# Second experts: gate function from the bank, limit behind it, routing weight on VectorE

**Profiler page.** One profiled execution on the slowest core, in us unless ns is written; L12 is line 12 of the kernel. 1 busy time (PEld: TensorE's weight loads), 2 busy tenths in 40 slices (PEclk: granted clock), 3 DMA queues, 4 the chain that ended last, 5 costly groups with the idle time before them and its releaser, 6 DMA issues.

```text
span 413.2 us, 6500 instructions; the slowest of 8 cores (406.6 to 413.2 us)
## 1 busy us (share of the span) xinstructions
PE 346.6 (84%) x2140; PEld 247.2 (60%) x2141; DVE 296.1 (72%) x692; ACT 269.8 (65%) x560; POOL 252.0 (61%) x294
## 2 busy tenths in 40 slices
PE   5878889999895788999999999998276777666996
PEld 5756656655563465566777777765044445445885
DVE  3789877777524798997586686666578884492896
ACT  2868877777522466898878878872248776543663
POOL 4566777664586344498888888865405443683153
PEclk9899999999997999999999999999869999899699
DMA  6540000000002002532332331110460000000000
GB/s 159 115 83 2 2 0 2 0 2 2 1 2 77 0 2 78 147 97 68 98 100 55 101 101 29 49 27 0 110 196 0 2 0 2 2 0 2 0 3 13
DMA packets 29026, 17.86 MB, mean 43 GB/s; under 512 B 3704, under 2 KB 27712, under 8 KB 28992
## 3 DMA queue, kind: packets, MB, share of 16 engines
q1 hardware_dynamic: 28848, 17.44, 16.1%
q10 hardware_dynamic: 144, 0.00, 0.0%
HBM read 17.30 MB, written 0.13 MB: 42 GB/s over the span
## 4 chain that ended last, share of the span: by engine, by line
PE 49%; DVE 19%; ACT 11%; issue 10%; POOL 8%; DMA 2%; SPq 0%; POOLq 0%; DVEq 0%; ACTq 0%
PE ps L278 9%; PE ps L280 8%; PE ps L279 8%; PE ps L1083 5%; PE ps L1056 3%; PE ps L1066 3%; POOL f_wl L217 2%; POOL a_prob L1902 2%; DMA a_prob<-in_L_attn_w_kv 2%; DVE f_val L2314 2%; ACT a_prob L739 2%; DVE ln_out L345 2%; ACT a_prob L1998 1%; DVE a_qz L1928 1%; DVE f_gate L2309 1%
## 5 line engine op out<-in xcount | busy, mean ns | idle before, releaser
L1606 POOL TENSOR_TENSOR f_hl<-f_hid,f_hh 128x1024 fp32r<-128x1024 f32 x19 | 54.1, 2846 | 12.3 <-ACT f_hh L1722 12.3
L1770 DVE TENSOR_TENSOR f_hl<-f_hid,f_hh 128x1024 fp32r<-128x1024 f32 x19 | 38.7, 2039 | 28.0 <-ACT f_hh L1722 28.0
L1601 POOL TENSOR_TENSOR f_wl<-f_raw,f_wh 128x1024 fp32r<-128x1024 f32 (+1 forms) x23 | 47.4, 2065 | 17.1 <-ACT f_wh L1715 15.9
L1749 ACT ACTIVATE f_act_h<-ps 128x512 f32<-128x512 f32 x80 | 47.0, 596 | 15.3 <-PE ps L280 15.1
L603 POOL TENSOR_SCALAR a_prob<-a_prob,a_rsum 128x130 f32<-128x130 f32 (+1 forms) x64 | 33.8, 545 | 24.9 <-DVE a_rsum L905 24.9
L1766 DVE TENSOR_TENSOR f_hid<-f_act_h,ps 128x1024 f32<-128x1024 f32 x40 | 46.8, 1209 | 0.4 <-PE ps L1649 0.4
L278 PE MATMUL ps<-f_xh,f_wh 128*128 128x512 f32 (+1 forms) x112 | 44.2, 394 | 1.0 <-ACT f_act_h L1749 0.9
L1722 ACT ACTIVATE f_hh<-f_hid 128x1024 fp32r<-128x1024 f32 x38 | 40.0, 1056 | 2.4 <-DVE f_hid L1766 2.4
L279 PE MATMUL ps<-f_xh,f_wl 128*128 128x512 f32 (+1 forms) x112 | 41.5, 371 | 0.0
L280 PE MATMUL ps<-f_xl,f_wh 128*128 128x512 f32 (+1 forms) x112 | 41.4, 370 | 0.0
L739 ACT ACTIVATE a_prob<-a_prob,a_nmax 128x130 f32<-128x130 f32 (+3 forms) x64 | 35.5, 558 | 6.5 <-DVE a_nmax L893 6.5
(11 more groups left out here) (360 smaller groups left out, 921.7 us busy)
## 6 DMA issues: line engine op xcount, KB each, us to landing
f_raw<-in_expert_gates SPq DMA_DIRECT2D x20, 256.0 KB, 3.2
f_raw<-in_expert_downs SPq DMA_DIRECT2D x20, 256.0 KB, 4.0
f_dense<-in_dense_pairs SPq DMA_DIRECT2D x4, 768.0 KB, 9.6
a_prob<-in_L_attn_w_kv SPq DMA_DIRECT2D x4, 256.0 KB, 7.9
a_prob<-in_L_attn_w_q SPq DMA_DIRECT2D x2, 256.0 KB, 6.4
a_prob<-in_L_attn_w_out SPq DMA_DIRECT2D x1, 512.0 KB, 5.3
x_resid<-in_x SPq DMA_DIRECT2D x2, 128.0 KB, 2.5
a_wqkv<-in_L_attn_w_qkv SPq DMA_DIRECT2D x1, 192.0 KB
```

The lines of the kernel that those rows point to most:

```text
L1601: pool.tensor_tensor(wl[n % WR][:, cols, :], raw[n % WR][:, cols, :], wh[n % WR][:, cols, :].bitcast(F32), ALU.subtract).then_inc(s["low_o ...
L1606: pool.tensor_tensor(hl[u % (R // 2)][:], hid[u % (R // 2)][:], hh[u % (R // 2)][:].bitcast(F32), ALU.subtract).then_inc(s["hl_odd"], 1)
L1749: act.activation(act_h[p % RA // 2][:, p % 2, :], k.bank(HB[p % len(HB)]), ACT.Silu).then_inc(s["act_done"], 1)
L1770: v.tensor_tensor(hl[u % (R // 2)][:], hid[u % (R // 2)][:], hh[u % (R // 2)][:].bitcast(F32), ALU.subtract).then_inc(s["hl_even"], 1)
```

**Timings so far.**

| what | value |
|---|---|
| time, median of 3 runs | 416.7 us (416.03 to 417.64) |
| the profiled execution, its own time | 414.44 us |
| its span (first to last instruction, slowest core) | 413.2 us |
| second experts: from the first hidden product to the last output product | 383.12 to 410.8 us |
| first combining product (TensorE, line 2246), and the hidden product behind it | start 389.50 and 389.70 us |
| last output products (line 2252, four), in the chain | start 410.07 us, 0.73 us |
| granted clock of TensorE, 382 to 387 / 387 to 392 / 392 to 407 us | 0.50 / 0.86 / 1.00 |
| busy in 397 to 402 us: TensorE, VectorE, ScalarE, GpSimd | 5.00, 4.89, 3.71, 2.79 us of 5 |
| GpSimd's multiply by the routing weight | 0.74 us each, 16 of them |

**Task.**

```python
def swiglu(x):
    g, v = (x[..., 0::2], x[..., 1::2])
    g = jnp.clip(g, None, LIMIT)          # 9.0
    v = jnp.clip(v, -LIMIT, LIMIT)
    return g * jax.nn.sigmoid(ALPHA * g) * (v + 1)   # 1.702
gate = xf @ gate_w
weights, sel = jax.lax.top_k(gate, k=TOP_K)          # 2 of 8
weights = jax.nn.softmax(weights, axis=-1)
h = jnp.einsum('ecd,td->tec', dense_1_w, xf) + dense_1_b[None]
h = swiglu(h)
y = jnp.einsum('edf,tef->ted', dense_2_w, h) + dense_2_b[None]
out = jnp.einsum('tkd,tk->td', jnp.take_along_axis(y, sel[:, :, None], axis=1), weights)
```

**Change tried.** ScalarE now takes Silu directly from the gate half in PSUM, with the bias (multiplied by 1.702 once, by GpSimd) added inside; the limit on the gate becomes a minimum with Silu's value at the limit, taken behind it. VectorE takes that minimum and multiplies by the routing weight straight from the combine's bank in one operation (`weigh`), clips the value (whose bias now has the 1 in it) and multiplies the two (`hid`). GpSimd does nothing per unit, and ScalarE no longer copies the routing weights. Both halves of a unit share one bank, four units deep, freed by one semaphore. The routing products stand one unit later (SPREAD 3), a combine waits for the weighing of the expert two before, and the second biases come behind the combine of w = SPREAD + 2.

```diff
--- before.py
+++ after.py
@@ -2144,11 +2144,13 @@
     dense, wh, wl = k.dense.raw, k.dense.high, k.dense.low
 
 
-    SPREAD, LAG = 2, 6
+    SPREAD, LAG = 3, 6
     R = 8
     TAKEN = -3.0e38
-    YB, GB, VB, CB, TB = 0, (1, 2), (3, 4), (5, 6), 7
+    YB, HB, CB, TB = 0, (1, 2, 3, 4), (5, 6), 7
+    DEPTH = len(HB)
     ALPHA, LIMIT = 1.702, 9.0
+    SILU_AT_LIMIT = ALPHA * LIMIT / (1.0 + math.exp(-ALPHA * LIMIT))
 
     with ExitStack() as ctx:
         def sb(name, shape, dt=F32):
@@ -2162,16 +2164,24 @@
         top, two = sb("top", [P, NQ, 8]), sb("two", [P, NQ, 8])
         tot, inv = (sb(n, [P, NQ]) for n in ("tot", "inv"))
         parts = sb("parts", [P, NQ, 3, NE1], BF16)
-        gate, val, sg, hid, hidw = ([sb(f"{n}{r}", [P, SQ]) for r in range(R)] for n in ("gate", "val", "sg", "hid", "hidw"))
-        ce = [sb(f"ce{e}", [P, SQ]) for e in range(NE1)]
-        names = ("w_split step zTr xh_ready xl_ready logits exp_in exp_out parts_ready ptr ct_out "
-                 "g_done v_done c_done g_out v_out c_out sig_out clipped h_done hid_done y_units y_all x_done")
+        val, sg, weighed, hidw = ([sb(f"{n}{r}", [P, SQ]) for r in range(R)] for n in ("val", "sg", "weighed", "hidw"))
+        gate_bias, value_bias = (sb(n, [P, UNITS]) for n in ("gate_bias", "value_bias"))
+        names = ("w_split step zTr xh_ready xl_ready logits exp_in exp_out parts_ready ptr ct_out ct32_out "
+                 "biases h_done c_done v_out sig_out clipped weighed_done hid_done y_units y_all x_done")
         s = {n: k.sem("f1_" + n) for n in names.split()}
         ps = k.ps
 
         def output_bank(t):
 
             return ps[:, (YB, TB)[t], 0:P]
+
+        def gate_bank(w):
+
+            return ps[:, HB[w % DEPTH], 0:SQ]
+
+        def value_bank(w):
+
+            return ps[:, HB[w % DEPTH], SQ:2 * SQ]
 
         def spread_at(w):
 
@@ -2189,18 +2199,9 @@
 
             @block.gpsimd
             def _(pool):
-                def weigh(w):
-                    e = w // FB
-                    pool.wait_ge(s["h_done"], w + 1)
-                    pool.wait_ge(s["c_out"], e + 1)
-                    if w >= R:
-
-                        pool.wait_ge(s["y_units"], w - R + 1)
-                    pool.tensor_tensor(hidw[w % R][:], hid[w % R][:], ce[e][:], ALU.mult).then_inc(s["hid_done"], 1)
-
                 layernorm_pool(k, pool, LN_EXPERTS1)
-                for w in range(UNITS):
-                    weigh(w)
+                pool.tensor_scalar(gate_bias[:], k.bias1[:, 0, :], ALPHA, None, ALU.mult)
+                pool.tensor_scalar(value_bias[:], k.bias1[:, 1, :], 1.0, None, ALU.add).then_inc(s["biases"], 1)
 
             @block.tensor
             def _(pe):
@@ -2218,31 +2219,34 @@
                 def hidden(w):
                     e, f = w // FB, w % FB
                     gate_at, value_at = slice(2 * f * P, (2 * f + 1) * P), slice((2 * f + 1) * P, (2 * f + 2) * P)
-                    if w >= 2:
-                        pe.wait_ge(s["g_out"], w - 1)
-                    split_product(pe, ps[:, GB[w % 2], 0:SQ], (wh[:, e, gate_at], wl[:, e, gate_at]), x).then_inc(s["g_done"], 1)
-                    if w >= 2:
-                        pe.wait_ge(s["v_out"], w - 1)
-                    split_product(pe, ps[:, VB[w % 2], 0:SQ], (wh[:, e, value_at], wl[:, e, value_at]), x).then_inc(s["v_done"], 1)
+                    if w >= DEPTH:
+                        pe.wait_ge(s["v_out"], w - DEPTH + 1)
+                    split_product(pe, gate_bank(w), (wh[:, e, gate_at], wl[:, e, gate_at]), x)
+                    split_product(pe, value_bank(w), (wh[:, e, value_at], wl[:, e, value_at]), x).then_inc(s["h_done"], 1)
 
                 def combine_parts():
 
                     pe.wait_ge(s["parts_ready"], 1)
                     for t in range(NQ):
                         pe.transpose(ps[0:ROWS, CB[0], :].bitcast(BF16)[:, t * P:(t + 1) * P],
-                                     parts[:, t, :, :].rearrange("p a e -> p (a e)"), k.ident_bf[:])
+                                     parts[:, t, :, :].rearrange("p a e -> p (a e)"), k.ident_bf[:]).then_inc(s["ptr"], 1)
                     for t in range(NQ):
                         last = pe.transpose(ps[0:NE1, CB[1], t * P:(t + 1) * P], comb[:, t, :], k.ident[:])
                     last.then_inc(s["ptr"], 1)
 
                 def second_biases():
-                    pe.wait_ge(s["ct_out"], 1)
+                    pe.wait_ge(s["ct32_out"], 1)
                     for t in range(NQ):
                         pe.matmul(output_bank(t), ct32[:, t * P:(t + 1) * P], k.bias2[:], start=True, stop=False, skip_group_check=True)
 
                 def combine(e):
+                    if e == 0:
+                        pe.wait_ge(s["ct_out"], 1)
+                    if e == 1:
+                        pe.wait_ge(s["ct32_out"], 1)
                     if e >= 2:
-                        pe.wait_ge(s["c_out"], e - 1)
+
+                        pe.wait_ge(s["weighed_done"], (e - 1) * FB)
                     pe.matmul(ps[:, CB[e % 2], 0:SQ], k.select1[:, e, :], ct[:], start=True, stop=True).then_inc(s["c_done"], 1)
 
                 def output(w):
@@ -2258,10 +2262,10 @@
                         hidden(w)
                     if w == SPREAD:
                         combine_parts()
-                    if w == SPREAD + 1:
-                        second_biases()
                     if spread_at(w) is not None:
                         combine(spread_at(w))
+                    if w == SPREAD + 2:
+                        second_biases()
                     if w >= LAG:
                         output(w - LAG)
 
@@ -2272,26 +2276,19 @@
                 act.wait_ge(s["exp_in"], 1)
                 act.activation(ex[:], ex[:], ACT.Exp).then_inc(s["exp_out"], 1)
 
-                def combine_out(e):
-                    act.wait_ge(s["c_done"], e + 1)
-                    act.activation(ce[e][:], ps[:, CB[e % 2], 0:SQ], ACT.Copy).then_inc(s["c_out"], 1)
-
                 def activate(w):
-                    act.wait_ge(s["g_out"], w + 1)
+                    act.wait_ge(s["h_done"], w + 1)
                     if w >= R:
-                        act.wait_ge(s["h_done"], w - R + 1)
-                    act.activation(sg[w % R][:], gate[w % R][:], ACT.Silu, scale=ALPHA).then_inc(s["sig_out"], 1)
-                    act.wait_ge(s["v_done"], w + 1)
-                    act.activation(val[w % R][:], ps[:, VB[w % 2], 0:SQ], ACT.Identity, bias=k.bias1[:, 1, w:w + 1]).then_inc(s["v_out"], 1)
-
+                        act.wait_ge(s["hid_done"], w - R + 1)
+                    act.activation(sg[w % R][:], gate_bank(w), ACT.Silu, bias=gate_bias[:, w:w + 1], scale=ALPHA).then_inc(s["sig_out"], 1)
+                    act.activation(val[w % R][:], value_bank(w), ACT.Identity, bias=value_bias[:, w:w + 1]).then_inc(s["v_out"], 1)
+
+                act.wait_ge(s["biases"], 1)
                 for w in range(UNITS):
                     if w == SPREAD:
-                        act.wait_ge(s["ptr"], 1)
-                        act.activation(ct[:], ps[0:ROWS, CB[0], :].bitcast(BF16)[:, 0:SQ], ACT.Copy)
-                        act.activation(ct32[:], ps[0:NE1, CB[1], 0:SQ], ACT.Copy).then_inc(s["ct_out"], 1)
+                        act.wait_ge(s["ptr"], NQ + 1)
+                        act.activation(ct32[:], ps[0:NE1, CB[1], 0:SQ], ACT.Copy).then_inc(s["ct32_out"], 1)
                     activate(w)
-                    if spread_at(w) is not None:
-                        combine_out(spread_at(w))
 
             @block.vector
             def _(v):
@@ -2302,22 +2299,22 @@
                 v.wait_ge(s["xh_ready"], 1)
                 v.tensor_tensor(xl[:], ps[:, TB, 0:SQ], xh[:].bitcast(F32), ALU.subtract).then_inc(s["xl_ready"], 1)
 
-                def gates(w):
-                    v.wait_ge(s["g_done"], w + 1)
+                def clip(w):
+                    v.wait_ge(s["v_out"], w + 1)
+                    v.tensor_scalar(val[w % R][:], val[w % R][:], 1.0 + LIMIT, 1.0 - LIMIT, ALU.min, ALU.max).then_inc(s["clipped"], 1)
+
+                def weigh(w):
+                    v.wait_ge(s["sig_out"], w + 1)
+                    v.wait_ge(s["c_done"], w // FB + 1)
+                    v.scalar_tensor_tensor(weighed[w % R][:], sg[w % R][:], SILU_AT_LIMIT, ps[:, CB[w // FB % 2], 0:SQ], ALU.min,
+                                           ALU.mult).then_inc(s["weighed_done"], 1)
+
+                def hid(w):
+                    v.wait_ge(s["clipped"], w + 1)
+                    v.wait_ge(s["weighed_done"], w + 1)
                     if w >= R:
-                        v.wait_ge(s["sig_out"], w - R + 1)
-                    v.tensor_scalar(gate[w % R][:], ps[:, GB[w % 2], 0:SQ], k.bias1[:, 0, w:w + 1], LIMIT, ALU.add,
-                                    ALU.min).then_inc(s["g_out"], 1)
-
-                def swiglu(w):
-                    v.wait_ge(s["v_out"], w + 1)
```

(22 more changed lines are left out.)

**Predicted.** VectorE, at 1.00 us per unit, would save several us, but TensorE's order, waiting for weighing, takes it back: 389.8, 399.2, 402.2, 407.1, then 409.8 against 410.8 before, given as -0.9 us; 415.8 us, range 413.4 to 418.2.

**Outcome.** New time over old: 1.004, so close to no change.

The kernel became slower: 418.12 us median against 416.42 us before, a ratio of 1.004 (95% interval 1.0026 to 1.0055), from 20 executions of each. In some executions, before the change and after it, the cores of a die show a lower granted clock and the time is longer; medians include these, ratios leave them out. The profiled execution took 418.64 us; its spans are 412.2 to 417.1 us, against 406.6 to 413.2 us before.

What follows compares the result with a forecast made beforehand.

Steps and rivals of the forecast that it cites:

- VectorE's saving: Second experts: without GpSimd's multiply and the gate operation, VectorE's unit falls from 1.42 to 1.00 us, alone saving several us.
- TensorE's order: Second experts: combining products wait for weighing, holding TensorE to two VectorE units per own unit and taking the saving back.
- logits to the first weighing: Start of the second experts' stage: first weighing near 389.8 us, one unit later than VectorE's loop before; 6.6 us.
- first weighing to unit 9 weighed: VectorE's run in the second experts: 9.4 us, from 389.8 to 399.2 us.
- unit 9 weighed to unit 11 weighed: Chain of 1.4 us on TensorE, 0.8 on ScalarE and 0.7 on VectorE, reaching unit 11 at 402.2 us.
- unit 11 weighed to the last addition: Stage end: 4.9 us to the last hidden product, then ScalarE 0.8, VectorE 1.1, last outputs 0.75: 409.8 us.
- VectorE's unit: Second experts: three operations started 0.20, about 0.46 and 0.34 us after one another, 1.00 us per unit.
- The clip's 0.20 us: VectorE, second experts: the start distance for the clip, running alone, within the 1.00 us unit.
- The end: After the last hidden product at 407.1 us: ScalarE 0.8, VectorE 1.1 and last outputs 0.75 us, bringing 409.8.
- The sum itself: Second experts' chain: unit 11 weighed at 402.2, end at 409.8 against 410.8 us before, given as -0.9 us.
- The clock, named as the way to slower: Stalls between experts 2 and 7 drop TensorE's clock from 1.00 to 0.50, about 420 us; chance of slower 0.13.
- GpSimd's part: Second experts: VectorE's clip takes 0.65 us beside GpSimd's multiply, 0.28 us with GpSimd idle.

**Why the prediction was wrong.**

**The main cause, shown.** The kernel took 418.12 us against 416.42 before. The stage of the second experts grew by 1.07 us at full clock (27.65 to 28.72 us), because a combining product on TensorE, which writes an expert's routing weights into one of two PSUM banks, now waits until VectorE has read that bank for the expert two before. TensorE works in a fixed order, so this wait also holds back every later hidden product and output. TensorE waits 3.2 us in all, ScalarE and VectorE get their units late, and VectorE ends 3.6 us later than it could (by the sum further down). With a third bank for the routing weights, and nothing else changed but one hidden bank fewer, the stage took 25.2 to 25.8 us and the kernel was 0.4% faster than before (ratio 0.9962, 0.9932 to 0.9991). With ScalarE copying the weights out of the bank again, the stage took 26.0 us and the kernel 414.97 us (ratio 0.9968). Spacing the products two units apart took TensorE's wait away too, but made VectorE wait for the products instead: stage 27.4 us, 416.66 us. All three leave the gate function, the late limit, the weighing on VectorE and the shared hidden banks as they are, so none of those is the loss.

**What was right.** The prediction said that VectorE's saving would be taken back by TensorE's order: the combining product of expert e stands behind hidden unit e+4 and waits until VectorE has weighed unit 2e-3, which is worst at expert 7, where this is unit 11, just computed. The trace shows waits of 0.33, 0.49, 0.83 and 1.59 us ahead of the products of experts 4 to 7, and after the last one 4.94 us until TensorE was through with the hidden products (403.98 to 408.92), with 4.9 forecast.

**What failed: the terms of the sum, each too small, two of them by most of a microsecond, in a sum whose result was 0.9 us.** The prediction was 415.8 us, 0.9 us below the 416.7 us before, and the kernel took 1.7 us more than before. The forecast length of the stage was 26.6 us (383.16 to 409.8), measured 28.7. Counted on a core at full clock:

| term | forecast | measured | miss |
|---|---|---|---|
| logits to the first weighing | 6.6 us | 6.85 | +0.2 |
| first weighing to unit 9 weighed (next combining product) | 9.4 us | 10.4 (390.38 to 400.76) | +1.0 |
| unit 9 weighed to unit 11 weighed | 3.0 us | 3.2 (400.76 to 403.98) | +0.2 |
| unit 11 weighed to the last addition | 7.6 us | 8.3 (403.98 to 412.25) | +0.7 |

- VectorE's unit was put at 1.00 us and is 1.06. An operation that needs the one just before it started 0.52 us after it, not 0.46. That is 0.5 us over nine units. The clip's 0.20 us, for which the rows that the prediction named show no distance, came out as 0.20. Another 0.35 us is one gap: the multiply of unit 8 starts 0.86 us behind its weighing and not 0.52 (398.89 to 399.75), which the trace puts to issue. It stands at the same unit in every kernel of this study from the change on; its cause was not tried. The last 0.07 us lie between the start of unit 9's weighing and the combining product behind it (0.47 us and not 0.40).
- The hand-over from TensorE to ScalarE was left out. ScalarE starts 0.20 us after the next product behind a finished hidden unit has started (408.92 to 409.12 at the last unit). This falls twice into the sum, in the third term and in the fourth.
- The end was taken to be bound by ScalarE, VectorE and one unit's outputs (2.65 us behind the last hidden product). It was TensorE's own queue: seven units of outputs, 28 products that start 0.11 us apart, 3.29 us with the last one's 0.28. The last unit's four could start only at 411.6 (408.92 + 24x0.11), and VectorE had ended at 411.14, so they did not wait for it.
- The sum itself was rounded up on its way: its own terms give 402.1 for the weighing of unit 11, where it has 402.2, and 409.6 at the end, where it has 409.8; and from 410.8 to 409.8 it is 1.0 us, not 0.9. Without this it would have forecast about 1.2 us of gain and missed by more.

So the direction was lost with the sizes: the result was the small difference of larger terms. Without starving, VectorE would have started its last multiply 6.85 + 15x1.06 + 0.52 + 0.35 = 23.6 us after the logits and ended it at 24.0; before, the last unit was ready for its output at 26.9 (383.16 to 410.07). That is a gain of 2.9 us. But VectorE ended at 27.6 (383.53 to 411.14), a loss of 3.6 us to starving, and from there to the last addition it is 1.1 us in place of 0.75, a loss of 0.35 us to TensorE's queue: -2.9 + 3.6 + 0.35 = +1.05, against 1.07 measured. With the weights copied by ScalarE, where nothing starved VectorE, it took 16.8 us from its first weighing to the start of its last multiply; 15x1.06 + 0.52 + 0.35 = 16.8 agrees.

**The clock, named as the way to slower, played a smaller part.** The prediction gave about 420 us if the stalls let the granted clock fall from 1.00 to 0.50. It did fall on three of eight cores, between about 399 and 410 us, and those cores took 1.4 to 2.9 us longer in the stage. Before the change none fell in the middle of the stage, and with the waits filled with unused products none of eight fell. But that kernel's time, 417.94 us (ratio 1.0034, 1.0017 to 1.0052), overlaps that of the change (1.0040, 1.0026 to 1.0055), and it is still 1.4 us slower than before without a fall in its trace. So the falls go with the stalls in the traces at hand, one execution of each kernel; by the two ratios their share of the 1.7 us is about 0.25 us, and the intervals don't separate it from zero. On core 7 the fall came right after a wait of 0.83 us, ahead of the longest one; on the two others it came behind the longest, 1.59 us, when TensorE was working again.

**GpSimd's part, right.** VectorE's clip took 0.65 us while GpSimd multiplied and takes 0.29 us now that GpSimd is idle. The Trainium skill, "SBUF — State Buffer" (section "Who interferes with whom"), says that a VectorE operation of this kind, when it runs in a mode that uses both pairs of ports, and GpSimd lock each other out of the pair they share. The trace agrees: before, the clip at 404.19 ran beside GpSimd's multiply of 403.95 to 404.69 and took 0.65 us, and the one at 388.12, ahead of GpSimd's first multiply, took 0.28 us.

**Why the wait can't just be dropped.** Two experts' weights in the two halves of one bank would also have given four places, but VectorE would read one half while TensorE writes the other. The Trainium skill, "PSUM — Partial Sum Buffer" (section "PSUM bank collisions raise a hardware error"), says that two engines on one bank and the same partitions at once collide, whichever columns they touch. That form wasn't tried; no run here shows the collision.

**What to carry to other kernels.**

When a reader gets faster by reading straight from the PSUM bank, the bank is held until that reader's turn, and the wait moves into the writer's queue, where it stops everything behind it. Write down for each such product which unit it waits for and which unit the writer has just issued: where the two meet (here unit 11 and unit 11), either another bank or a copy is worth more than the operation that was saved. Spacing the products out is no free cure, since then the reader waits for them. And when a forecast is a small difference of two larger terms, its direction is worth little: price a dependent pair of operations by rows of just that (0.52 us here, not 0.46), add the hand-over each time the chain goes from one engine to the next (0.20 us from TensorE to ScalarE here), and count what still stands in the last engine's queue.

**What the runs showed that was not expected.**

- A combining product, put at the 0.20 us from its start to the next, adds 0.40 us to a unit of TensorE when it stands between hidden products and outputs: outputs of two units with one combining product between them start 2.72 us apart, and a unit without one takes 1.16 us. The product behind the hidden unit starts 0.21 instead of 0.12 us after the last one, and the outputs take 0.47 instead of 0.36 us to the next start.
- TensorE's granted clock fell to 0.50 on 3 of 8 cores in a stretch with waits of 0.33 to 1.59 us, and on the other cores with the same waits it stayed at 1.00.
- A gap of 0.44 to 0.46 us on VectorE ahead of one multiply (unit 8, where 0.1 us is usual), in all five kernels from the change on, with nothing in the trace that it waits for in four of them. It is the first multiply that the program lets wait for a unit's outputs, and the later ones, which wait as well, have no such gap.
